# A ViT block with a soft mixture of experts: phi normalised with its columns on partitions, the first group's experts ahead of the others, first low parts on POOL

### What does this kernel compute?

```python
h = tok(x)                       # 16x16 patches, einsum('nsd,cd->nsc') + b: 8 images x 64 tokens, width 192
h = h + attn(layernorm(h))       # softmax attention, one head, 64 tokens per image
h = h + ffn(layernorm(h))
# ffn: E, S, H = 32 experts, 32 slots, 768 hidden
xn   = l2norm(x, axis=2)
phin = scale * l2norm(phi, axis=0)                     # phi is [192, 32, 32]
logits = einsum("bld,des->bles", xn, phin)
d_w = softmax(logits, axis=-1)                         # over the 32 slots of one expert
c_w = softmax(logits.reshape(b, l, E * S), axis=-1)    # over all 1024 slots
slots = einsum("bld,bles->besd", xn, d_w)
h  = gelu(einsum("besd,edh->besh", slots, w1) + b1)
eo = einsum("besh,ehd->besd", h, w2) + b2
out = einsum("bkd,blk->bld", eo, c_w)
```

### What does the change do?

Tokens: the input of a token tile is laid out on the host so that a tile is one contiguous piece, and the attention weights are loaded first, phi last. Phi: it is loaded transposed (columns on partitions, `phT`), its squares are summed by ScalarE with an accumulator, it is scaled by ScalarE, transposed by TensorE, and split from PSUM 512 columns at a time. The first expert's slots (and the logits, the exponentials and the sums that they need) are made first: of the last token tile only the first group's 128 columns go through maximum, exponential and sum before the slots, the sums of group 1 follow, those of groups 2 to 7 and the gates are made by VectorE during the first three experts; the gate transposes and the b2 product move to the fourth expert. The first two low parts of w1 and the first of w2 are subtracted on POOL. In every group but the last, ScalarE's high part of w2 for the fourth expert comes after the copies of the next group's slots. Removed functions are shown by their first line; the new sorting numbers of `turns` are left out for all engines but POOL.

```diff
+ALL, OWN, REST = slice(0, EG * S), slice(0, S), slice(S, EG * S)
+FIRST_SLOTS = (((1, ALL), (0, OWN), (2, OWN), (3, OWN)), ((0, REST), (2, REST), (3, REST)))
+MORE = len(FIRST_SLOTS[1])
...
+        def slot_bank(q, first=False):
+            bank = (R[:, G, :], R[:, 2, :], Y[:, 0, :], Y[:, 1, :])[q] if first else R[:, (G, 0, 1, 2)[q], :]
+            return bank.rearrange("p (b n) -> p n b", b=4)
...
             def tokens_in(t):
-                c = slice(P * t, P * t + P)
-                sp.dma_start(xTs[:, :, c], xT[:, :, c]).then_inc(tok_in[t], 16)
+                sp.dma_start(xTs[:, t, :, :], xT[t]).then_inc(tok_in[t], 16)
+            sp.dma_start(wat[:, :], wattnA).then_inc(attn_in, 16)
+            sp.dma_start(watC[:, :], wattnC).then_inc(attn_in, 16)
             sp.dma_start(wtk, wtokT).then_inc(wtok_in, 16)
             tokens_in(0)
             sp.dma_start(rb[:, :], tokbias.partition_broadcast(P)).then_inc(bias_in, 16)
-            sp.dma_start(scl[:, :], scale.partition_broadcast(P)).then_inc(bias_in, 16)
-            sp.dma_start(wat[:, :], wattnA).then_inc(attn_in, 16)
-            sp.dma_start(watC[:, :], wattnC).then_inc(attn_in, 16)
-            sp.dma_start(phA[:, :], phi[0:P, :]).then_inc(phi_in, 16)
-            sp.dma_start(phC[:, :], phi[P:D, :]).then_inc(phi_in, 16)
             for t in range(1, NT):
                 tokens_in(t)
+            sp.dma_start(scl[:, :], scale.partition_broadcast(P)).then_inc(scl_in, 16)
+            sp.dma_start(phT[:, :, :], phi).then_inc(phi_in, 16)
             for e in range(EG):
                 load(e, e)
...
+            def w1_first(e):
+                pool.wait_ge(w1_hi, e + 1)
+                nc.gpsimd.tensor_tensor(w1l[:, e, :], raw[:, e, 0:W1], w1h[:, e, :].bitcast(F32),
+                                        ALU.subtract).then_inc(w1_lo, 1)
+            def w2_first(_):
+                pool.wait_ge(w2_hi, 1)
+                nc.gpsimd.tensor_tensor(w2s[:, 0, :, D:2 * D], raw[:, 0, W1:W1 + W2].rearrange("p (t d) -> p t d", t=HT),
+                                        w2s[:, 0, :, 0:D].bitcast(F32), ALU.subtract).then_inc(w2_lo, 1)
...
+            turns((w1_first, (34.2, 37.5,)), (w2_first, (19.7,)), (pow1, (11.0, 13.4, 16.1, 22.4,)),
+                  (phi_pow, (17.5,)), (pow2, (25.5, 31.8, 36.9, 41.5,)), (first_dwn, (40.2, 48.1, 49.0, 50.6,)))
...
+                if first:
+                    pool.wait_ge(rE1_up, 1)
+                    pool.wait_ge(sl_mm, 4)
+                    for t in range(NT):
+                        weights(dwn, 1, t, rE).then_inc(dwn_up, 1)
+                    pool.wait_ge(gate_up, 1)
...
-            def phi_squares(_):
+            def phi_squares(half):
+                act.wait_ge(phi_in, 16)
+                for c in range(4 * half, 4 * half + 4):
+                    x = nc.scalar.activation(junk[:, c, :], phT[:, c, :], ACT.Square, accum_out=pss[:, c:c + 1])
+                x.then_inc(phsq_up, 1)
+            def phi_scale(half):
+                act.wait_ge(phs_up, 1)
+                for c in range(4 * half, 4 * half + 4):
+                    x = nc.scalar.activation(phT[:, c, :], phT[:, c, :], ACT.Copy, scale=phs[:, c:c + 1])
+                x.then_inc(phin_up, 1)
+            def phi_hi(part):
+                for a in range(2):
+                    n = slice(512 * a, 512 * a + 512)
+                    act.wait_ge(phT_mm, 2 * part + (a + 1))
+                    if part == 0:
+                        nc.scalar.activation(phAh[:, n], Y[:, a, :], ACT.Copy).then_inc(phh_up, 1)
+                    else:
+                        nc.scalar.activation(phCs[0:DC, n], Y[0:DC, a, :], ACT.Copy).then_inc(phh_up, 1)
...
+            def slots_hi_first(part):
+                for k, (q, n) in enumerate(FIRST_SLOTS[part]):
+                    x = (xABh, xCh)[q // 2]
+                    act.wait_ge(sl_mm, q + 1)
+                    if part:
+                        act.wait_ge(sl_lo, k + 2)
+                    nc.scalar.activation(images(x, q % 2)[:, n, :], slot_bank(q, True)[:, n, :],
+                                         ACT.Copy).then_inc(sl_hi, 1)
...
             def logits(t):
                 act.wait_ge(lgm_up, t + 1)
-                nc.scalar.activation(pe_exp[:, t, :], pe_exp[:, t, :], ACT.Exp).then_inc(lge_up, 1)
+                near = slice(0, GC if t == NT - 1 else E * S)
+                nc.scalar.activation(pe_exp[:, t, near], pe_exp[:, t, near], ACT.Exp).then_inc(lge_up, 1)
+            def logits_rest(_):
+                act.wait_ge(rest_up, 1)
+                nc.scalar.activation(pe_exp[:, NT - 1, GC:], pe_exp[:, NT - 1, GC:], ACT.Exp).then_inc(lge_up, 1)
+            def expert_max(t):
...
+                            if first and i == EG - 1:
+                                act.wait_ge(gT_mm, 1)
+                                nc.scalar.activation(gateT[:, :], Y[0:E, 0, :], ACT.Copy).then_inc(gT_up, 1)
+                            if i == (EG - 1 if first else 1):
                                 act.wait_ge(cwT_mm, j + 1)
                                 wait(act, comb, j)
                                 nc.scalar.activation(cwT[:, :], R[:, G, :], ACT.Copy).then_inc(cwT_up, 1)
                             if i == 2 and not last:
                                 slots_hi(j + 1)
+                                w2_split(e + 1, (i + 1) % 2, (i + 1) % EG, j + (i + 1) // EG)
...
+            def slots_lo_first(part):
+                for n, (q, cols) in enumerate(FIRST_SLOTS[part]):
+                    hi, lo = ((xABh, xABl), (xCh, xCl))[q // 2]
+                    dve.wait_ge(sl_hi, 4 * part + n + 1)
+                    nc.vector.tensor_tensor(images(lo, q % 2)[:, cols, :], slot_bank(q, True)[:, cols, :],
+                                            images(hi, q % 2)[:, cols, :].bitcast(F32), ALU.subtract).then_inc(sl_lo, 1)
...
+            def subtract_max(t, lg, a, b):
+                link(nc.vector.tensor_reduce(mE[:, t, a:b], lg, AX.X, ALU.max))
+                return nc.vector.tensor_tensor(by_expert(pe_exp[:, t, :], a, b), lg,
+                                               mE[:, t, a:b].unsqueeze(2).broadcast_to([P, b - a, S]), ALU.subtract)
...
+                if t < NT - 1:
+                    dve.wait_ge(lg_mm, 2 * t + 2)
+                    lg = logit_banks(t).rearrange("p a (e s) -> p (a e) s", s=S)
+                    subtract_max(t, lg, 0, E).then_inc(lgm_up, 1)
+                else:
+                    dve.wait_ge(lg_mm, 2 * t + 1)
+                    subtract_max(t, by_expert(logit_banks(t)[:, 0, :], 0, EG), 0, EG).then_inc(lgm_up, 1)
+            def less_max_rest(_):
+                t = NT - 1
+                subtract_max(t, by_expert(logit_banks(t)[:, 0, :], EG, E // 2), EG, E // 2)
+                dve.wait_ge(lg_mm, 2 * t + 2)
+                subtract_max(t, by_expert(logit_banks(t)[:, 1, :], 0, E // 2), E // 2, E).then_inc(rest_up, 1)
...
+            def sum_of(t, a, b):
+                link(nc.vector.tensor_reduce(sE[:, t, a:b], by_expert(pe_exp[:, t, :], a, b), AX.X, ALU.add))
+                return nc.vector.reciprocal(rE[:, t, a:b], sE[:, t, a:b])
             def sums(t):
                 dve.wait_ge(lge_up, t + 1)
-                link(nc.vector.tensor_reduce(sE[:, t, :], pe_exp[:, t, :].rearrange("p (e s) -> p e s", s=S), AX.X,
-                                             ALU.add))
-                nc.vector.reciprocal(rE[:, t, :], sE[:, t, :]).then_inc(rE_up, 1)
+                sum_of(t, 0, EG).then_inc(rE_up, 1)
+            def sums_next(_):
+                dve.wait_ge(lge_up, NT + 1)
+                link(nc.vector.tensor_reduce(sE[:, :, EG:2 * EG],
+                                             pe_exp[:, :, GC:2 * GC].rearrange("p t (e s) -> p t e s", s=S), AX.X, ALU.add))
+                nc.vector.reciprocal(rE[:, :, EG:2 * EG], sE[:, :, EG:2 * EG]).then_inc(rE1_up, 1)
+            def sums_rest(t):
+                link(sum_of(t, 2 * EG, E))
...
-            def phi_square_sum(_):
             def phi_sums(_):
-            def phi_diagonals(_):
+                dve.wait_ge(phsq_up, 2)
+                nc.vector.tensor_scalar(pss[:, :], pss[:, :], L2_EPS2, None, ALU.max).then_inc(phss_up, 1)
+            def phi_factor(_):
                 dve.wait_ge(pinv_up, 1)
-            def phi_scale(_):
-            def phi_lo(_):
+                dve.wait_ge(scl_in, 16)
+                nc.vector.tensor_scalar(phs[:, :], pinv[:, :], scl[:, 0:1], None, ALU.mult).then_inc(phs_up, 1)
...
+                    if first and i < 3:
+                        sums_rest(i)
+                    if first and i == 2:
+                        sums_rest(3)
+                        gates(0)
...
-            def phi_norms(q):
...
-            def phi_spread(_):
+            def phi_T(part):
+                if part == 0:
+                    pe.wait_ge(id_up, 2)
+                    pe.wait_ge(gqk_up, 1)
+                for a in range(2):
```

(162 more changed lines are left out.)

136 lines of the change are left out of this document (39 added, 97 removed).

### Where does the old version spend its time?

How to read it: one execution, slowest core, us unless ns; L and a number is a source line. 1 busy time by engine, 2 the same in 40 slices (tenths; PEclk the granted TensorE clock), 3 DMA queues, 4 the chain that set the end, 5 groups by cost and what they waited for, 6 DMA issues and landing times.

```text
span 345.4 us, 7547 instructions
## 1 busy us (share of the span) xinstructions
PE 313.8 (91%) x2620; PEld 287.4 (83%) x2620; DVE 256.8 (74%) x421; ACT 220.8 (64%) x461; POOL 45.2 (13%) x83
## 2 busy tenths in 40 slices
PE   6499688379999999999999999999999999999993
PEld 6398555269999998999899989998999899989992
DVE  0236869976888878878887888788878887887752
ACT  1035514447887688767876878687868767876740
POOL 1013311050021022003100310031003102100000
PEclk9879959969999999999999999999999999999997
DMA  4994000000454555454445535553654454545012
GB/s 161 231 398 185 1 3 0 0 0 2 138 183 128 194 163 173 149 171 160 160 163 174 165 147 179 196 189 107 229 195 161 123 196 160 171 148 165 23 44 68
DMA packets 23052, 48.40 MB, mean 140 GB/s; under 512 B 2397, under 2 KB 14333, under 8 KB 23038
## 3 DMA queue, kind: packets, MB, share of 16 engines
q1 hardware_dynamic: 23038, 48.21, 43.4%
HBM read 41.51 MB, written 0.39 MB: 121 GB/s over the span
## 4 chain that ended last, share of the span: by engine, by line
PE 76%; DVE 11%; issue 5%; DMA 3%; ACT 2%; SPq 1%; POOL 1%; DVEq 0%
PE R L863 22%; PE EO L876 20%; PE R L856 12%; PE EO L877 9%; PE Y L890 3%; PE R L821 3%; DMA watC<-wattnC_dram 3%; DVE xCl L512 2%; PE R L721 2%; DVE xABl L512 1%; ACT xABh L363 1%; PE R L922 1%; DMA eog<-eot 1%; DVE w1l L478 1%; DVE xnp L556 1%
## 5 line engine op out<-in xcount | busy, mean ns | idle before, releaser
L876 PE MATMUL EO<-w2s,hh 128*128 128x384 f32 x384 | 114.3, 362 | 0.0
L877 PE MATMUL EO<-w2s,hl 128*128 128x192 f32 x384 | 96.1, 250 | 0.0
L351 ACT ACTIVATE hf<-R,raw 128x256 f32<-128x256 f32 x192 | 73.5, 479 | 31.5 <-PE R L863 31.5
L876 PEld LDWEIGHTS EO<-w2s,hh 128*128 128x128 f32 x384 | 72.2, 188 | 2.8 <-issue 1.9
L877 PEld LDWEIGHTS EO<-w2s,hl 128*128 128x128 f32 x384 | 73.4, 191 | 0.0
L496 DVE TENSOR_TENSOR hl<-hf,hh 128x512 fp32r<-128x512 f32 x96 | 63.5, 690 | 4.1
L863 PE MATMUL R<-xABh,w1h 128*128 128x256 f32 x192 | 57.6, 300 | 0.0
L863 PE MATMUL R<-xABl,w1h 128*128 128x256 f32 x192 | 54.2, 282 | 0.0
L863 PE MATMUL R<-xABh,w1l 128*128 128x256 f32 x192 | 54.2, 282 | 0.0
L478 DVE TENSOR_TENSOR w1l<-raw,w1h 128x1152 fp32r<-128x1152 f32 x32 | 43.4, 1355 | 12.2 <-ACT w1h L333 12.2
L483 DVE TENSOR_TENSOR w2s<-raw,w2s 128x1152 fp32r<-128x1152 f32 x32 | 44.6, 1395 | 0.6 <-ACT w2s L338 0.6
(11 more groups left out here) (168 smaller groups left out, 434.1 us busy)
## 6 DMA issues: line engine op xcount, KB each, us to landing
raw<-wts_dram SPq DMA_DIRECT2D x32, 579.0 KB, 4.9
raw<-wts_dram SPq DMA_DIRECT2D x32, 576.0 KB, 4.0
eog<-eot SPq DMA_DIRECT2D x64, 96.0 KB, 2.9
pe_exp<-xT_dram SPq DMA_DIRECT2D x4, 384.0 KB, 10.5
eog<-wtokT_dram SPq DMA_DIRECT2D x1, 576.0 KB, 3.8
phA<-phi_dram SPq DMA_DIRECT2D x1, 512.0 KB, 9.1
wat<-wattnA_dram SPq DMA_DIRECT2D x1, 385.5 KB
out_dram<-xn SPq DMA_DIRECT2D x2, 192.0 KB, 2.0
```

The source lines that it names most:

```text
L351: g = nc.scalar.activation(hf[:, at:at + ROWS], R[:, k, m * ROWS:(m + 1) * ROWS], ACT.Gelu, bias=raw[:, slot, W1 + W2 + t:W1 + W2 + t + 1])
L876: mm(EO[:, r, 0:2 * D], hh[:, par, t, rows], w2s[:, par, t, :], start=(t == 0), stop=False)
L877: x = mm(EO[:, r, 0:D], hl[:, par, t, rows], w2s[:, par, t, 0:D], start=False, stop=(t == HT - 1))
```

### What were the times without the change?

| | before |
|---|---|
| time, median of 3 runs (lowest, highest) | 349.43 us (348.77, 352.69) |
| profiled execution: time, span | 347.72 us, 345.4 us |
| busy PE / DVE / ACT / POOL | 313.8 / 256.8 / 220.8 / 45.2 us |
| slots of group 0 begin (PE, L821) | 70.37 us |
| first matmul of the first expert (PE, L856) | 76.18 us |
| 22 to 76 us: PE / DVE / ACT busy of 54 | 39.70 / 45.18 / 24.64 us |
| mean granted clock of PE, 22 to 76 us / 76 to 112 us | 0.84 / 1.00 |

### What was predicted before the run?

The prediction took VectorE to bound the kernel before the first expert, and PE to be full once experts run. 349.4 - 15 (earlier start) + 5 (given back) made about 339, with less low clock 338 us, range 332 to 344.

### Faster or slower?

Change in run time: -3.5%.

The changed kernel takes 336.12 us (median of 4 runs, 334.71 to 337.27), the kernel before 349.3 us on the same chip: the ratio is 0.9647, 95% interval 0.9599 to 0.9694, so 3.5% faster. The profiled execution took 334.71 us, its span is 332.9 us, 12.5 us less than the 345.4 us of before. In the new kernel the first matmul of an expert is on L953, the new slots on L924, the later ones on L908.

What follows compares the result with a forecast made beforehand.

Steps and rivals of the forecast that it cites:

- an earlier start of 15 us: Before the first expert: it starts at 59 to 63 us instead of 76.18, about 15 us earlier.
- 5 us given back: After the first expert starts: 4 us of PE stall in the first experts plus 1 us for POOL subtractions.
- 14 us of relief: Before the first expert: VectorE loses 14 us of work, from low parts, phi, sums with a reciprocal, gates and slots.
- not all of it becomes time: Before the first expert: tile chains through PE, ScalarE and POOL show underneath, so not all 14 us shorten the start.
- Earlier data: Token loads: the second tile's product begins at about 13 us instead of 17.88, third and fourth following closely; some 4 to 6 us.
- 3 us of VectorE's relief: Normalising phi before the first expert: VectorE is relieved of 3 of its 6 us on phi.
- Low parts on POOL: Before the first expert: VectorE is relieved of three low parts at 1.35 us each, 4.0 us.
- The collision that was forecast: POOL subtractions, about 2.6 us each at 1152 elements, can stretch VectorE instructions, one earlier to 2.32 us; 1 us taken.
- Near experts first: Softmax before the slots: VectorE is relieved of most of four sums plus a reciprocal (4.4 us) and the gates (1.7 us).
- This stall: First three experts: nearly 7 us of deferred VectorE work, partly ahead of the fifth expert's low parts, stalls PE 4 us.
- only moves: The b2 product, in its new place: it only moves, with no time added in the sum.
- The clock: PE, less idle, is less often at a low clock: about 339 us becomes 338.

### Why was the prediction right, with two terms too small?

The forecast was 338 us (332 to 344), the kernel took 336.1. The sum was an earlier start of 15 us and 5 us given back; in the profiles it is 20.1 and 7.6. Both terms were too small, and as they have opposite signs the time came out closer than either of them: that part is luck.

- **The main cause.** The kernel is faster because the first expert starts 20.1 us earlier, at 56.05 us instead of 76.18; the experts' steady part is as long as before (197.7 us from the sixth to the thirtieth). Up to there VectorE is busy 34.32 us instead of 48.20 and idle 21.7 instead of 28.0: 13.9 us less work and 6.2 us less waiting make the 20.1 us. The prediction counted 14 us of relief, and was right in that. It was wrong where it said that not all of it becomes time and put the whole start at 15 us: VectorE's waits got shorter as well. Less work for VectorE is not enough for it, though: with phi's new method alone in the kernel before, VectorE has 5.0 us less to do (43.19 instead of 48.20) and the first expert starts no earlier (76.36 us). What shortened the waits is not separated; earlier tokens and the higher clock are candidates.
- **Earlier data, put at 4 to 6 us.** The second token tile's product begins at about 11 us (17.88 before), and this was worth more than forecast inside the new order: with tokens strided and phi ahead of them again the changed kernel's first expert starts 8.5 us later (2.4 of these are one VectorE instruction that a POOL subtraction stretched) and it takes 344.5 us. The same loads in the kernel before give 3.0 us of start and 345.7 us. The gains of the parts do not add: what a part frees is time only if the next one in line is free as well.
- **Phi.** The prediction booked 3 us of VectorE's relief to it. Alone in the kernel before it moved neither start nor time (76.36 us, ratio 0.9975, interval up to 1.0011): VectorE waited up to 4.02 us for TensorE instead. What it is worth in the new order was not tried.
- **Low parts on POOL, booked as 4.0 us of relief and 1 us of cost.** With the three subtractions back on VectorE the changed kernel starts 4.7 us later and takes 4.9 us more (341.0; by the ratios 3.7). The collision that was forecast is in the trace: an instruction of VectorE on one column took 1.55 us at 34.72 us where it takes 0.16 elsewhere, while POOL subtracted from 33.59 to 36.26 us. This 1.4 us lies ahead of the first expert, so it is inside the 20.1 us and no part of what is given back. The Trainium skill, page "SBUF — State Buffer", section "Who interferes with whom", says that a VectorE instruction with two SBUF inputs contends with a GpSimd (POOL) instruction that reads SBUF, that one in a two-port mode contends with GpSimd too, and that the later one blocks for the whole of the other. The traces agree: that instruction has two SBUF inputs and ended with POOL's, at 36.27 us, and the reduction and the subtraction out of PSUM at 36.67 and 37.93 us ran beside POOL's next subtraction (36.87 to 39.09 us) in 1.23 and 1.22 us, their usual length.
- **Near experts first.** With the full softmax and the gates ahead of the slots again the changed kernel starts 6.3 us later but is only 2.0 us slower (338.1 us, intervals overlapping): this part of the change mostly moves work.
- **Given back, 5 forecast, 7.6 measured.** VectorE's deferred work holds the fifth expert: TensorE waits 3.90 us, and fourth to fifth is 13.1 us, 3.4 more than before. This stall was forecast at 4; the other 1 us of the 5 was for POOL's subtractions. Behind this wait the granted clock is 0.67 for 5.2 us and the fifth expert's first products take 1.5 us more. The step that failed is that the b2 product "only moves": its 1.49 us stood before in a wait of TensorE for the first Gelus. That wait stays (1.45 us at 61.17 us), and the product is paid for in full behind the fourth expert. The gate transposes, earlier beside other waits, add 0.44 us. The rest, 0.75 us, is the last combine, the same matmuls in 2.48 us instead of 1.73 after the same idle 2.4 us, with a granted clock of 0.59 instead of 0.83. These are 3.4 + 1.5 + 1.5 + 0.4 + 0.8 = 7.6 us. The last of them is not the change's doing as far as the profiles show: in the ten kernels profiled here this combine took 1.54 to 2.85 us after the same idle, and in the kernel before with only its loads changed 2.33. With the deferred sums left out the kernel took 332.0 us, 4.1 less; the wait was 1.25 us with a clock of 1.00 behind it, and the first to the sixth expert took 4.1 us less. That settles the sums as the cause of 4.1 of the 6.9 us given back among the first experts; the moved b2 product and gate transposes (1.9 us) still stand in that profile.
- **The clock**, for which 1 us was taken: mean 0.97 of the full clock until the first expert, 0.84 before. How much of the 20 us this gives is not separated.
- **Open.** The loads, the POOL subtractions and the near experts first, each undone alone in the changed kernel, make 8.5 + 4.7 + 6.3 = 19.5 us of start (and 8.4, 4.9 and 2.0 of time), but they overlap, so this is no account. The loads and phi's method together in the kernel before moved the start by only 0.3 us in the one profile taken, and took 346.4 us. The new order of the stages and the smaller slot copies were not tried by themselves.

### What carries over to other kernels?

Undo each part of a composite change in the new kernel as well as adding it to the old one: the same loads were worth 3 us in one and 8 in the other, and phi's new method nothing in the old. Before work is deferred past a start, look at what idle time its old place filled, and put it behind what the next stage waits for: moved behind the second group's low parts, the gates let the fifth expert start 2.4 us earlier. Work given to POOL should not start right ahead of a short VectorE instruction on the chain: here such instructions took 1.55 to 2.59 us instead of 0.16 to 0.23.

### What was not expected of the hardware?

An instruction of VectorE on 128x8 elements took 2.59 us when POOL's 2.63 us subtraction had started 0.07 us ahead of it, and 0.23 us when it was 0.11 us ahead of POOL. Both had waited for the same POOL instruction, a power of 1.65 us, and one thing goes with their order in all five traces: POOL's subtraction also needs ScalarE's high part of w2. Where that was ready before the power ended, POOL went on at once and VectorE came second (2.59 and 2.58 us, with the deferred sums left out and with the old loads). Where it ended 0.04 to 0.07 us after the power, VectorE came first (0.23 us in three profiles: the changed kernel, the one with the full softmax first and the one with the gates late). So two events less than 0.1 us apart decide over 2.4 us at the head of the chain; whether this also spreads the times of the changed kernel (334.71 to 337.27 us) is not shown.

Waits of TensorE can cost more than their length: after an idle 3.90 us at 84.4 to 88.3 us the mean granted clock was 0.67 over the next 5.2 us, and the products of an expert's first layer took 5.15 us in the chain instead of 3.68 in the later groups. After 1.32 and 1.25 us of idle at the same place, with the gates late and with the deferred sums left out, the clock stayed 1.00.
